# Graph network on one core: the edge rows of the first convolution made in the earlier edge pass and kept in a table

**Trace summary.** How to read it: one execution, slowest core, us unless ns; L and a number is a source line. 1 busy time by engine, 2 the same in 40 slices (tenths; PEclk the granted TensorE clock), 3 DMA queues, 4 the chain that set the end, 5 groups by cost and what they waited for, 6 DMA issues and landing times. The chain is left out here.

```text
span 5186.7 us, 109571 instructions
## 1 busy us (share of the span) xinstructions
PE 4299.3 (83%) x17898; PEld 3284.8 (63%) x17898; DVE 4220.2 (81%) x21717; ACT 2962.5 (57%) x10810; POOL 3098.9 (60%) x2997
## 2 busy tenths in 40 slices
PE   2656666679899999999999988899999999999980
PEld 1444444445577777777777764677777777777750
DVE  5555555568799999999999976799999999999978
ACT  0000000013188888888888882188888888888881
POOL 5777777710466666666666640566666666666630
PEclk9787777789999999999999988999999999999985
DMA  2444444435677766777776744677776777677744
GB/s 68 118 119 118 118 117 118 118 101 170 189 213 211 208 206 206 211 210 210 206 209 206 211 140 141 206 215 207 209 209 205 212 206 211 202 208 210 213 122 149
DMA packets 587857, 924.14 MB, mean 178 GB/s; under 512 B 95202, under 2 KB 414696, under 8 KB 587189
## 3 DMA queue, kind: packets, MB, share of 16 engines
q0 software_dynamic: 171408, 540.40, 35.7%
q1 hardware_dynamic: 415782, 376.74, 23.9%
HBM read 845.44 MB, written 71.34 MB: 177 GB/s over the span
## 5 line engine op out<-in xcount | busy, mean ns | idle before, releaser
L1134 POOL DMA_INDIRECT e_kv<-kv,src x1664 | 1619.3, 973 | 694.3 <-issue 317.7
L1380 ACT ACTIVATE e_vals<-e_kvj,e_ex 128x65 f32<-128x65 f32 x6656 | 1750.2, 334 | 0.0
L1195 PE MATMUL e_sum<-e_vals,e_mask 128*128 128x260 f32 x3328 | 1076.4, 406 | 205.1 <-ACT e_vals L1380 204.9
L1239 DVE TENSOR_TENSOR e_kvj<-e_kv,e_e 128x512 f32<-128x512 f32 x1664 | 1125.9, 677 | 70.2 <-DMA e_kv<-kv,src 30.6
L1249 DVE CUSTOM_DVE_ANT_0 e_kvj<-e_kvj,e_q 128x64 f32<-128x64 f32 x6656 | 1076.6, 218 | 63.5 <-PE e_q L1156 4.4
L1146 PE MATMUL e_e<-e_we,e_ea 112*128 112x256 f32 x3328 | 1009.4, 384 | 31.3 <-DMA e_ea<-attr_tiles 15.8
L1156 PE MATMUL e_q<-q,e_pick 128*128 x3328 | 1001.1, 382 | 26.6 <-POOL e_pick L1124 26.2
L1147 PE MATMUL e_e<-e_we,e_ea 112*128 112x256 f32 x3328 | 991.6, 379 | 0.0
L488 PE MATMUL e_sum<-e_x,e_mask 128*128 x1664 | 586.3, 501 | 408.5 <-DMA e_x<-x_rows,e_src 275.5
L1124 POOL TENSOR_SCALAR e_pick<-e_spots,own 128x512 f32<-128x512 bf16 x416 | 658.0, 1582 | 436.2 <-DMA e_spots<-locals 428.3
L466 POOL DMA_INDIRECT e_x<-x_rows,e_src x783 | 741.2, 947 | 265.5 <-issue 181.0
(11 more groups left out here) (204 smaller groups left out, 3138.8 us busy)
## 6 DMA issues: line engine op xcount, KB each, us to landing
e_ea<-attr_tiles SPq DMA_DIRECT2D x1664, 112.0 KB
e_spots<-locals SPq DMA_DIRECT2D x208, 256.0 KB, 4.4
e_kv<-kv,src POOLq DMA_INDIRECT x1664
kv<-n_proj_rows SPq DMA_DIRECT2D x98, 256.0 KB
n_x<-x_rows SPq DMA_DIRECT2D x98, 128.0 KB, 2.2
e_block_cols<-cols SPq DMA_DIRECT2D x98, 128.0 KB
skip<-e_block_rows SPq DMA_DIRECT2D x98, 128.0 KB
n_skip<-skip SPq DMA_DIRECT2D x98, 128.0 KB, 2.3
```

The lines of the kernel that those rows point to most:

```text
L1134: e.indirect_dma_start(out=kv[:, u, :], out_offset=None, **rows_of(kv_rows, k["src"][:, i:i + 1])).then_inc(kv_got[u], 16)
L1195: e.matmul(sums[n % 2][:, 0:VALS], mask[:, n % R, :], vals[:, n % R, :], start=True, stop=True).then_inc(summed, 1)
L1239: e.tensor_tensor(kvj[:, ka:va + 1:va - ka, :, 0:C], kv[:, i % NG, :].rearrange("p (t d) -> p t d", t=2).rearrange(by_head_kv, h=H), pe_e[ ...
L1380: by_weight = e.activation(vals[:, n % R, h * HV:(h + 1) * HV], kvj[:, 2 + n % NV, h, :], ACT.Copy, scale=ex[:, b % 2, h, r:r + 1])
```

**Starting point.**

| what | value |
|---|---|
| median of 3 runs | 5184.88 us |
| profiled execution | 5188.51 us, span 5186.7 us |
| TensorE busy | 4299.3 us (83%) |
| VectorE busy | 4220.2 us (81%) |
| ScalarE busy | 2962.5 us (57%) |
| GpSimd busy | 3098.9 us (60%) |
| data moved | 924.14 MB, mean 178 GB/s |
| granted TensorE clock, mean | 0.931 |

**Task.**

```python
# L0: weighted neighbours
messages = edge_val[:, None] * embeddings[edge_src]
neighbor_emb = segment_sum(messages, edge_dst, num_segments=n)
...
# L1: _tconv, called twice (relu between), H = 4 heads of C = 64
e = (edge_attr @ We).reshape(-1, H, C)
kj = k[src] + e
vj = v[src] + e
logits = einsum('ehc,ehc->eh', q[dst], kj) / sqrt(C)
# softmax over the edges of each dst, then
agg = segment_sum(vj * a[:, :, None], dst, num_segments=n)
return agg.reshape(n, H * C) + x @ Ws + bs
...
x = layernorm(x + L0(x, src, dst, edge_weight))
x = layernorm(x + L1(x, edge_index, edge_attr_194))
```

**Change tried.** Pass e0 gets three more duties for each of the 783 tiles: load the tile's transposed attributes (112 x 256 float32), multiply them by the edge weight of the first convolution (two products), and let ScalarE copy the rows to SBUF, from where they are stored in a table in HBM (128 x 256 float32). Pass e1 loads a tile's rows from the table in place of its attributes, makes no edge product, and its VectorE addition reads the rows from SBUF and not from PSUM. Pass e2 stays as it was.

```diff
-def edge_pass_weighted(nc, k, t, s, own_table):
+def edge_pass_weighted(nc, k, t, s, own_table, w_edge, e_table):
...
+    NE, NR = 6, 4
...
+        we = ph.sb("we", [s.ka, 2, D])
+        ea = ph.sb("ea", [s.ka, NE, 2 * P])
+        e_rows = ph.sb("e_rows", [P, NR, D])
+        pe_e = [ph.psum("e0"), ph.psum("e1")]
...
             @block.sync
...
+                def load_attrs(i):
+                    if i >= NE:
+                        e.wait_ge(e_done, i - NE + 1)
+                    e.dma_start(ea[:, i % NE, :], t["attr_tiles"][i]).then_inc(ea_got[i % NE], 16)
+
+                def store_rows(i):
+                    e.wait_ge(e_copied, i + 1)
+                    e.dma_start(e_table[i], e_rows[:, i % NR, :]).then_inc(e_stored[i % NR], 16)
...
                 for i in range(T):
+                    if i + NE - 1 < s.tiles:
+                        load_attrs(i + NE - 1)
+                    if 0 <= i - 1 < s.tiles:
+                        store_rows(i - 1)
...
+                def edge_product(i):
+                    e.wait_ge(ea_got[i % NE], 16 * (i // NE + 1))
+                    if i >= 2:
+                        e.wait_ge(e_copied, i - 1)
+                    e.matmul(pe_e[i % 2][:, 0:D], ea[:, i % NE, 0:P], we[:, 0, :], start=True, stop=False)
+                    e.matmul(pe_e[i % 2][:, 0:D], ea[:, i % NE, P:2 * P], we[:, 1, :],
+                             start=False, stop=True).then_inc(e_done, 1)
...
                     if i < s.tiles:
+                        edge_product(i)
                         gathered(i)
...
+            @block.scalar
+            def _(e):
+                for i in range(s.tiles):
+                    e.wait_ge(e_done, i + 1)
+                    if i >= NR:
+                        e.wait_ge(e_stored[i % NR], 16 * (i // NR))
+                    e.activation(e_rows[:, i % NR, :], pe_e[i % 2][:, 0:D], ACT.Copy).then_inc(e_copied, 1)
...
-def edge_pass_attention(nc, name, k, t, s, w_edge, kv_rows, pens, locals16, singles, skip_of):
+def edge_pass_attention(nc, name, k, t, s, w_edge, e_table, kv_rows, pens, locals16, singles, skip_of):
...
-                def load_attrs(i):
+                def load_edges(i):
                     n = tile.at(i)
                     if i >= NE:
-                        e.wait_ge(e_done, i - NE + 1)
-                    e.dma_start(ea[:, i % NE, :], t["attr_tiles"][bass.ds(n, 1), :, :].rearrange("o k c -> (o k) c")
+                        e.wait_ge(e_done if e_table is None else kvj_done, i - NE + 1)
+                    tiles = t["attr_tiles"] if e_table is None else e_table
+                    e.dma_start(ea[:, i % NE, :], tiles[bass.ds(n, 1), :, :].rearrange("o k c -> (o k) c")
...
                     if i + 1 < T:
-                        edge_product(i + 1)
+                        if e_table is None:
+                            edge_product(i + 1)
                         query(i + 1)
...
-                    e.wait_ge(e_done, i + 1)
+                    if e_table is None:
+                        e.wait_ge(e_done, i + 1)
+                        edge = pe_e[i % 2][:, 0:D]
+                    else:
+                        e.wait_ge(ea_got[i % NE], 16 * (i // NE + 1))
+                        edge = ea[:, i % NE, :]
...
-                                    pe_e[i % 2][:, 0:D].unsqueeze(1).to_broadcast([P, 2, D]).rearrange(by_head_kv, h=H),
+                                    edge.unsqueeze(1).to_broadcast([P, 2, D]).rearrange(by_head_kv, h=H),
...
-        edge_pass_weighted(nc, k, t, s, own)
+        edge_pass_weighted(nc, k, t, s, own, t["w_edge1"], e_rows)
...
-        edge_pass_attention(nc, "e1", k, t, s, t["w_edge1"], kv[0], pens, locals16, singles, skip_of[0])
+        edge_pass_attention(nc, "e1", k, t, s, None, e_rows, kv[0], pens, locals16, singles, skip_of[0])
```

More of the change, by code:

```diff
@@ L441, in edge_pass_weighted @@
         sums = [ph.psum(f"sum{u}") for u in range(SUMS)]
+        we = ph.sb("we", [s.ka, 2, D])
+        ea = ph.sb("ea", [s.ka, NE, 2 * P])
+        e_rows = ph.sb("e_rows", [P, NR, D])
+        pe_e = [ph.psum("e0"), ph.psum("e1")]
+        ea_got, e_stored = ph.sems("ea_got", NE), ph.sems("e_stored", NR)
+        w_got, e_done, e_copied = ph.sem("w_got"), ph.sem("e_done"), ph.sem("e_copied")
         x_got = ph.sems("x_got", gangs)
@@ L451, in _ @@
                 e.dma_start(src[:], t["src_cols"]).then_inc(src_got, 16)
+                def load_attrs(i):
[5 more added lines that the diff above has]
+                    e.dma_start(e_table[i], e_rows[:, i % NR, :]).then_inc(e_stored[i % NR], 16)
+                e.dma_start(we[:], w_edge).then_inc(w_got, 16)
+                for i in range(NE - 1):
+                    load_attrs(i)
                 own.load_weights(e)
                 for i in range(T):
+                    if i + NE - 1 < s.tiles:
+                        load_attrs(i + NE - 1)
+                    if 0 <= i - 1 < s.tiles:
+                        store_rows(i - 1)
                     if i in own.due:
@@ L457, in _ @@
                 own.all_stored(e)
+                for u in range(NR):
+                    e.wait_ge(e_stored[u], 16 * len(range(u, s.tiles, NR)))
             @block.gpsimd
@@ L475, in gathered @@
                     e.wait_ge(x_got[tile // GANG % gangs], 16 * many)
+                def edge_product(i):
[5 more added lines that the diff above has]
+                             start=False, stop=True).then_inc(e_done, 1)
+                e.wait_ge(w_got, 16)
                 e.wait_ge(slotted, 3)
@@ L1004, in edge_pass_attention @@
     with Phase(nc, name) as ph:
-        we = ph.sb("we", [s.ka, 2, D])
-        ea = ph.sb("ea", [s.ka, NE, 2 * P])
+        if e_table is None:
+            we = ph.sb("we", [s.ka, 2, D])
+            pe_e = [ph.psum("e0"), ph.psum("e1")]
+        ea = ph.sb("ea", [s.ka if e_table is None else P, NE, D])
         kv = ph.sb("kv", [P, NG, 2 * D])
@@ L1015, in edge_pass_attention @@
         ex = ph.sb("ex", [P, 2, H, ROWS])
-        pe_e = [ph.psum("e0"), ph.psum("e1")]
         pe_q = [ph.psum("q0"), ph.psum("q1")]
@@ L1097, in load_runs @@
                                     .to_broadcast([1, H, BATCH])).then_inc(runs_got[j % 2], 16)
-                e.dma_start(we[:], w_edge).then_inc(w_got, 16)
+                if e_table is None:
+                    e.dma_start(we[:], w_edge).then_inc(w_got, 16)
                 load_spots(0)
                 for i in range(NE - 1):
-                    load_attrs(i)
+                    load_edges(i)
                 load_spots(1)
@@ L1106, in _ @@
                     if i + NE - 1 < T:
-                        load_attrs(i + NE - 1)
+                        load_edges(i + NE - 1)
                     if i % CH == 4 and i // CH >= 1 and i // CH + 1 < T // CH:
@@ L1196, in sum_up @@
                              start=True, stop=True).then_inc(summed, 1)
-                e.wait_ge(w_got, 16)
-                edge_product(0)
+                if e_table is None:
+                    e.wait_ge(w_got, 16)
+                    edge_product(0)
                 query(0)
@@ L1396, in build @@
     skip_of = [(cols[c], t[f"w_proj{c + 1}"][:, :, 3 * D:], t[f"b_proj{c + 1}"][:, 3 * D:], skip[c]) for c in (0, 1)]
+    e_rows = scratch("e_rows", [s.tiles, P, D])
     with ExitStack() as keep:
         k = tables(nc, keep, t, s, pens, locals16, singles)
-        edge_pass_weighted(nc, k, t, s, own)
+        edge_pass_weighted(nc, k, t, s, own, t["w_edge1"], e_rows)
         node_pass_resnorm(nc, k, t, s, own, x1, kv[0], cols[0])
-        edge_pass_attention(nc, "e1", k, t, s, t["w_edge1"], kv[0], pens, locals16, singles, skip_of[0])
+        edge_pass_attention(nc, "e1", k, t, s, None, e_rows, kv[0], pens, locals16, singles, skip_of[0])
         node_pass_hidden(nc, k, t, s, skip[0], kv[1], cols[1])
-        edge_pass_attention(nc, "e2", k, t, s, t["w_edge2"], kv[1], pens, locals16, singles, skip_of[1])
+        edge_pass_attention(nc, "e2", k, t, s, t["w_edge2"], None, kv[1], pens, locals16, singles, skip_of[1])
         node_pass_last(nc, k, t, s, skip[1], x1, out)
```

**Forecast.** Gathers on GpSimd bound the weighted edge pass before, TensorE with DMA close below after; in the first attention pass TensorE and VectorE were both 93 to 94% busy. 5185 + 140 - 45 = 5280 us, range 5205 to 5400.

**After the run.** New time over old: 1.0188, so slower.

The changed kernel takes 5283.46 us (median of 8 runs, 5277.55 to 5294.39) against 5188.28 us for the kernel before in the same comparison: a ratio of 1.0188, 95% interval 1.0176 to 1.0199. It is 95 us slower.

The account below looks back on a forecast made before the run.

Parts of the forecast that it names:

- two of its terms: Whole program: the weighted edge pass longer by about 140 us; the first attention pass shorter by 40 to 50 us.
- its floor: Weighted edge pass: three products a step plus block products need about 1.36 us of TensorE, about 1090 us for some 1010.
- the surcharge for two limits that lie close together: Weighted edge pass: with TensorE at 1.36 and DMA at 1.34 us a step, about 1.43 us a step was expected.
- The estimate of the traffic: Weighted edge pass: gather 0.45 us, attributes 0.40, store 0.45, with the rest 1.34 us a step on the DMA engines.
- the price used: Weighted edge pass: a recorded matmul taken at 0.219 us at full clock, so a float32 product of two costs 0.44 us.
- The 45 us: First attention pass: TensorE's part of VectorE's idle time, 27 us in 1000, gives back 40 to 50 us over some 1710.
- the wide addition: First attention pass: VectorE's wide addition was expected to stay at 676 ns.

**Why the total was right, and two of its terms were not.**

The forecast was 5280 us in a range of 5205 to 5400, and the kernel takes 5283.46 us, 1.0188 times the kernel before. The total is right by luck, because two errors of 60 and 55 us cancelled: the weighted edge pass, the first one, cost 80 us and not 140, and the first attention pass lost 10 us where 45 were to come back.

**Main cause, shown: in the weighted edge pass TensorE becomes the limit.** The pass was held by GpSimd's gathers at 1.25 us each. With one float32 product a step made into three, TensorE is busy for 599 of 600 us at full clock, at 600/444 = 1.35 us a step, and the pass grows from 1013.6 to 1093.8 us. With all the added DMA traffic taken away and the products kept the pass takes 1092.0 us. The forecast named this limit and its floor, 1.36 us a step and about 1090 us for the pass.

**The step that failed in that pass was the surcharge for two limits that lie close together.** The forecast put 1.43 us for a step because the DMA engines, estimated at 1.34 us a step, would get in TensorE's way. The estimate of the traffic was good: with the products taken out and the traffic kept, a tile takes 600/447 = 1.34 us and the pass 1069.5 us. But with both in place, the DMA engines 0.97 busy, TensorE waited less than 2 us in 600 for attributes and for the copies of its rows. The likely reason, argued and not tried, is that the transfers run ahead into rings of six tiles of attributes, four of rows and 64 of gathered rows. With the traffic the pass takes 1092.8 us and without it 1092.0. Here the two limits don't add; the higher one holds, and the lower one is hidden whole. It is not harmless: either the products or the traffic alone would have made the pass 78 or 56 us longer, so taking away one of them buys little.

**TensorE's clock rose with its load, and the price used was that of full clock.** Before, TensorE was busy for 61% of the pass at a granted clock of 0.79, and a recorded matmul took 121.84/357 = 0.34 us of busy time. After the change, at 1.00, it took 600/2767 = 0.217 us, the price the forecast had taken from the attention pass. The clock is only part of that difference: 0.34 is 1.57 times 0.217, and 1/0.79 is 1.27. In the attention pass after the change a recorded matmul took 354.45/1176 = 0.30 us at 0.89. What makes up the rest was not tried.

**The attention pass: relief was worth a third of what was forecast.** The 45 us were read from VectorE's idle time that ended with TensorE. The relief by itself was measured: without the products and with VectorE reading PSUM as before, the pass takes 1753.2 us for 1767.7, 14.5 us less. The waits didn't go away. VectorE's waits for the sums grew from 8.5 to 15.3 us in 1000, and those for the block product (a node block times a weight, about every 17th step) stayed at 17.0 for 17.7; over the whole pass VectorE was idle for 170.6 us, for 172.2 before. Most of the 14.5 us is busy time, 1582.6 us for 1595.5. A likely reading, argued and not tried, is that these waits measure how long one product takes once its inputs are there, and not how full TensorE is. VectorE was busy for 93% before and is after; it held the pace of this pass all along.

**The attention pass: a cost was left out.** The forecast kept the wide addition (attribute rows plus gathered keys and values, 128 x 512) at 676 ns since its second operand only moved from PSUM to SBUF. The addition takes 692 ns, and GpSimd's gathers take 1140 ns for 973, its picks (which make the masks for TensorE's query products) 1739 for 1579; TensorE's query product waits 112.7 us in 1000 for picks, for 2.2, of which 70.7 us stay with the operand in PSUM. With the operand read from PSUM again and all else as in the change, the lengths fall back to 673 and 976 ns and the pass from 1777.7 to 1753.2 us: the operand in SBUF costs 24.5 us, and 24.5 - 14.5 is the 10 us by which the pass got longer. VectorE's busy time holds 21.1 of the 24.5 us (1603.8 us for 1582.6), 17.3 of them in the wide addition.

With GpSimd idle the same addition from SBUF takes 679 ns and never more than 693; so the cost is contention between VectorE and GpSimd, not a slower read. The gathers' transfers, which were gone in that run too, aren't the cause: in the changed kernel all 34 additions of more than 0.76 us ran beside a pick, and the 93 that no GpSimd instruction overlapped took 0.69 us at most, in a pass whose DMA share is 0.71 all through. TensorE's clock, 0.89 in place of 1.00, isn't to blame: with the products put back the clock is 1.00 and the addition takes 703 ns and the pass 1817.7 us, the longest of all.

The Trainium skill's page "SBUF — State Buffer", in "SBUF: two separate sides", states that VectorE and GpSimd share a pair of SBUF ports, and that a VectorE instruction with two SBUF inputs and a GpSimd instruction that reads SBUF exclude each other. The runs agree that the two hold each other up: gather and pick gained 167 ns and 160 ns. The page also states that whichever starts first keeps the ports for its whole instruction while the other waits, and here the measurement differs. The longest addition, 1.23 us for a median of 0.684, had begun 0.62 us before a pick of 2.05 us and ended 1.4 us before the pick's end, so both were lengthened and neither waited for the other's end; most additions beside a gather show nothing.

The Trainium skill's page "VectorE: DVE Perf Modes", in its section on the TRN2 errata, gives (N + 151)/0.96 ns for a float32 addition, 691 ns for 512 elements. Here the medians are 680 ns from PSUM and 684 ns from SBUF, so it is near for both places.

What stays open: why products put back on TensorE cost 40 us when VectorE reads SBUF and only 14.5 us when it reads PSUM. Of the 40 us, 25.2 are idle time of VectorE and 14.8 busy time. That run also makes VectorE wait for a product nobody needs, and TensorE is as busy as before the change with GpSimd slowed down; the runs don't part the two. What within a GpSimd instruction holds the addition up stays open too.

**What to carry to other kernels.**

Work moved into a pass with an idle engine is free only up to the next limit of that pass: add up every engine's work and the DMA traffic for the new step and take the largest sum. In this case, where the transfers run ahead through rings, a second sum just below it added nothing. Work taken off an engine that isn't the limit gives back little even if VectorE's waits name it: here 14.5 us for some 45% of TensorE's matmuls. And before an operand of VectorE moves from PSUM to SBUF, look at what GpSimd does in that stage; here two SBUF operands beside busy gathers and picks cost 24.5 us in 832 steps.

**What the runs showed of the hardware that was not expected.**

- A float32 addition of 128 x 512 with both operands in SBUF takes 684 ns in the median for 680 with one in PSUM, but beside a busy GpSimd its mean is 692 and its longest 1234 ns, and an indirect gather issued from GpSimd takes 1140 ns for 973. With GpSimd idle the longest is 693 ns. Every addition of more than 0.76 us ran beside a pick, and ended before it.
- The DMA engines ran at 0.96 to 0.97 of their time and 292 GB/s for a whole pass, loads, stores and gathers together, without slowing TensorE: 2767 recorded matmuls in 600 us with that traffic, 2774 with a share of 0.38.
- TensorE's granted clock was 0.79 with 61% of busy time in the weighted pass, 1.00 with 100%, and 0.89 in the attention pass with 70%. 1.00 is its upper level, 2.4 GHz, and the others are means between the two levels. With the operand in PSUM the attention pass took 1753.2 us at 0.90 in its middle, less than the 1767.7 us at 1.00.
